# Sixteen experts of a routed stage written out in a row, their bounds read two experts ahead

### What does this kernel compute?

```python
xn = _layernorm(x, axis=-1)
s = _L0_attn_ref(xn, Wq, Wk, Wv, Wu, Wo)
# the expert part, on x = xn.reshape(-1, 256); E = 16, I = 176
shared = _silu_and_mul(x @ shared_gate_up_w.T) @ shared_down_w.T
shared = shared * jax.nn.sigmoid(x @ sgate_w.T)
routing_weights = jax.nn.softmax(x @ gate_w.T, axis=-1)
topk_w, topk_ids = jax.lax.top_k(routing_weights, 4)
def body(acc, ew):
    w13_e, w2_e, e = ew
    coef = jnp.sum(jnp.where(topk_ids == e, topk_w, 0.0), axis=-1)
    h = _silu_and_mul(x @ w13_e.T)
    return acc + (h @ w2_e.T) * coef[:, None], None
sparse_out, _ = jax.lax.scan(body, zeros, (w13, w2, arange(16)))
out = x_in + s * silu(shared + sparse_out)
```

### What does the change do?

The loop over pairs of experts goes: on TensorE, VectorE and ScalarE the sixteen experts are written out one behind the other. The two register loads that stood ahead of an expert's first tile go too. Three bounds are read ahead of the stage, and bound e + 3 is read in expert e, on TensorE between the second and the third group of products of its first tile, on the other two engines behind the first tile. The loop over the other tiles of an expert stays, as do the programs of SyncE and GpSimd.

```diff
@@ over_experts and expert_tiles @@
-        def over_experts(body):
-            body(0, 0, True)
-            def pairs(eng):
-                with eng.Fori(0, E // 2 - 1) as j:
-                    for p in (1, 0):
-                        body(j * 2 + 2 - p, p, False)
-            return pairs
-
-        def expert_tiles(eng, e, first_tile, next_tile):
-            f = route["first"]
-            g0 = eng.value_load(f[0:1, bass.ds(e, 1)], min_val=0, max_val=NTILE - 5)
-            g1 = eng.value_load(f[0:1, bass.ds(e + 1, 1)], min_val=1, max_val=NTILE - 4)
+        def bound(eng, e):
+            return eng.value_load(route["first"][0:1, e:e + 1], min_val=0, max_val=NTILE - 4)
+
+        def expert_tiles(eng, bounds, e, first_tile, next_tile):
+            g0, g1 = bounds[e], bounds[e + 1]
             first_tile(g0)
+            if len(bounds) == e + 3 and e + 3 <= E:
+                bounds.append(bound(eng, e + 3))
             with eng.If(g1 > g0 + 1):
                 with eng.Fori(g0 + 1, g1) as g:
                     next_tile(g)
@@ ScalarE (VectorE likewise, with its own tile) @@
+                bounds = [bound(act, e) for e in range(3)]
                 high_x(0)
-                def expert(e, p, first):
-                    expert_tiles(act, e, lambda g: tile(g, not first), tile)
-                over_experts(expert)(act)
-                expert(E - 1, 1, False)
-                tiles = act.value_load(route["first"][0:1, E:E + 1], min_val=1, max_val=NTILE - 4)
-                result(tiles - 1)
+                for e in range(E):
+                    expert_tiles(act, bounds, e, lambda g: tile(g, e > 0), tile)
+                result(bounds[E] - 1)
@@ TensorE @@
-                def up(g, p, down_before=None):
+                def up(g, p, down_before=None, meanwhile=None):
...
                     def between(c):
                         if c == 1:
                             transpose(g + 1)
+                        if c == 0 and meanwhile is not None:
+                            meanwhile()
                         if c == 2 and down_before is not None:
                             down(g - 1, down_before)
...
+                bounds = [bound(pe, e) for e in range(3)]
                 transpose(0)
-                def expert(e, p, first):
+                for e in range(E):
+                    p = e % 2
                     def first_tile(g):
                         pe.wait_ge(w_ready, e + 1)
-                        up(g, p, None if first else 1 - p)
+                        up(g, p, 1 - p if e else None, lambda: bounds.append(bound(pe, e + 3)) if e + 3 <= E else None)
                     def next_tile(g):
                         up(g, p, p)
-                    expert_tiles(pe, e, first_tile, next_tile)
-                over_experts(expert)(pe)
-                expert(E - 1, 1, False)
-                tiles = pe.value_load(route["first"][0:1, E:E + 1], min_val=1, max_val=NTILE - 4)
-                down(tiles - 1, 1)
+                    expert_tiles(pe, bounds, e, first_tile, next_tile)
+                down(bounds[E] - 1, 1)
```

More of the change, by code:

```diff
@@ L1392, in tile @@
                     ffn.low0(nc, dve, g, 0)
+                bounds = [bound(dve, e) for e in range(3)]
                 dve.wait_ge(landed, 16)
@@ L1398, in _ @@
                 copy_rows(1)
-                def expert(e, p, first):
-                    expert_tiles(dve, e, tile, tile)
-                over_experts(expert)(dve)
-                expert(E - 1, 1, False)
+                for e in range(E):
+                    expert_tiles(dve, bounds, e, tile, tile)
             @block.tensor
```

### What did one profiled run look like?

The page is one execution under the profiler, slowest core; times in us unless marked ns, Lnnn a source line. Parts: engine busy times, 40 slices in busy tenths (PEclk is TensorE's granted clock), DMA queues, the critical chain, the costliest instruction groups (busy, mean ns, idle before and its releaser), DMA issues. The chain is left out here.

```text
span 718.8 us, 17346 instructions
## 1 busy us (share of the span) xinstructions
PE 648.1 (90%) x4516; PEld 597.4 (83%) x4517; DVE 498.2 (69%) x1299; ACT 345.8 (48%) x773; POOL 377.4 (53%) x452
## 2 busy tenths in 40 slices
PE   4899888899798899999999999999979999999970
PEld 3788777789687899999999999999968888888860
DVE  6758739458777577777777777777615676767678
ACT  3344454364534456565656565656533434343432
POOL 0957577676762033333334334433047777777760
PEclk9999999999999899999999999999989999999995
DMA  8538348464732556556566666544433565454543
GB/s 286 190 127 274 126 145 276 161 209 153 235 129 76 157 159 196 188 185 218 176 199 201 192 197 197 179 156 131 133 117 96 161 214 161 125 158 129 156 122 118
DMA packets 83914, 122.33 MB, mean 170 GB/s; under 512 B 8864, under 2 KB 67232, under 8 KB 83744
## 3 DMA queue, kind: packets, MB, share of 16 engines
q1 hardware_dynamic: 69568, 79.08, 34.3%
q0 software_dynamic: 14304, 42.75, 18.8%
HBM read 66.48 MB, written 55.31 MB: 169 GB/s over the span
## 5 line engine op out<-in xcount | busy, mean ns | idle before, releaser
L1542 POOL DMA_INDIRECT ye<-yg,row x128 | 131.4, 1027 | 71.1 <-issue 38.4
L1197 POOL CAST w_hi<-w_raw 128x256 fp32r<-128x256 f32 x70 | 31.8, 496 | 154.4 <-PE e_psD L1085 154.4
L372 POOL DMA_INDIRECT xg<-stage,row_b x64 | 63.7, 996 | 26.4 <-issue 18.9
L1097 ACT CAST e_hm_s<-e_hm 64x256 fp32r<-64x256 f32 x71 | 28.8, 406 | 97.6 <-PE e_psD L1085 97.6
L1578 ACT CAST h_hi<-h 128x512 fp32r<-128x512 f32 (+1 forms) x42 | 26.1, 620 | 68.2 <-DVE h L1599 61.8
L1111 DVE TENSOR_TENSOR e_hm<-e_psM,e_sgm 64x256 f32<-64x256 f32 x71 | 30.3, 426 | 39.7 <-ACT e_sgm L1092 38.7
L1202 POOL TENSOR_TENSOR w_lo<-w_raw,w_hi 128x256 fp32r<-128x256 f32 (+1 forms) x70 | 57.2, 846 | 1.2
L1382 DVE TENSOR_TENSOR x_lo<-e_psX,x_hi 128x512 f32 (+1 forms) x72 | 49.8, 692 | 9.2 <-ACT x_hi L1337 6.6
L1116 DVE TENSOR_TENSOR e_hm_s<-e_hm,e_hm_s 64x256 fp32r<-64x256 f32 x71 | 33.5, 472 | 29.5 <-ACT e_hm_s L1097 28.9
L1071 PE MATMUL e_psM<-x_hi,w_hi 128*128 x142 | 43.0, 303 | 8.5 <-issue 4.6
L1599 DVE TENSOR_TENSOR h<-s_psU,sg 128x512 f32<-128x512 f32 x35 | 24.1, 690 | 33.3 <-PE s_psU L1682 21.0
(11 more groups left out here) (264 smaller groups left out, 2333.1 us busy)
## 6 DMA issues: line engine op xcount, KB each, us to landing
stage<-xg SPq DMA_DIRECT2D x75, 256.0 KB, 2.8
yg<-y SPq DMA_DIRECT2D x71, 256.0 KB, 2.5
w_raw<-wffn POOLq DMA_DIRECT2D x14, 640.0 KB, 4.5
xin<-x SPq DMA_DIRECT2D x16, 256.0 KB, 4.2
yg<-zero SPq DMA_DIRECT2D x16, 256.0 KB, 4.7
xg<-zero SPq DMA_DIRECT2D x16, 256.0 KB, 2.2
w_raw<-x SPq DMA_DIRECT2D x16, 256.0 KB, 4.4
out<-w_raw SPq DMA_DIRECT2D x16, 256.0 KB, 2.7
```

Source lines behind the costliest of these rows:

```text
L372: nc.gpsimd.indirect_dma_start(xg, bass.IndirectOffsetOnAxis(ap=row_b[:, b % 2, t, k:k + 1].bitcast(mybir.dt.uint32), axis=0), xn[b][:, t, ...
L1197: last = nc.gpsimd.tensor_copy(w_hi[:, c:c + H], raw[:, c:c + H])
L1542: nc.gpsimd.indirect_dma_start(ye[:, m % YRING, s, k, :], None, yg, bass.IndirectOffsetOnAxis(ap=row4[:, tile_of(m) + s, k:k + 1].bitcast( ...
```

### What were the times without the change?

| | |
|---|---|
| time, median of 3 | 723.83 us (723.15 to 726.62) |
| time of the profiled execution | 720.49 us |
| its span in the trace | 718.8 us |
| granted TensorE clock, mean | 0.976 |
| TensorE busy | 648.1 us (90%) |
| VectorE busy | 498.2 us (69%) |
| GpSimd busy | 377.4 us (53%) |
| ScalarE busy | 345.8 us (48%) |
| first and last start of the transposes of the routed stage | 237.4 and 517.4 us |

### What happened to the run time?

New time over old: 0.9906, so faster.

The changed kernel took 716.73 us (median of four runs, 715.9 to 719.32) beside 723.49 us before: a ratio of 0.9906, with a 95% interval of 0.9877 to 0.9936. That is 6.8 us less, and by the interval 4.6 to 8.9 us.

What follows compares the result with a forecast made beforehand. The prediction took TensorE to set the pace where the change acts, with some 12 us lost at waits. Gains of 7 - 1.4 + 0.5, about 6 us, gave 718.0 us, range 713.5 to 724.5.

Steps and rivals of the forecast that it cites:

- the boundaries lose some 12 us: Routed stage: TensorE's weight loads stood still ahead of tiles' first products, 12.5 us in 23 places, taken as the bound.
- the change gets 7 of them: Boundaries between experts: of the 12 us lost about 5 stay and 7 go.
- they lose it by TensorE's own loads, address arithmetic and loop end: Expert boundaries on TensorE: first product 1.16 us after the last, not 0.12 us, about 1.04 us lost at each.
- 0.5 us for VectorE and ScalarE: The same loads leaving these two engines should shorten waits for the low part of the rows, adding 0.5 us gain.
- a boundary keeps 0.35 us: Each of fifteen expert boundaries still loses 0.35 us, since the inner loop's exit and the wait stay; about 5 us.
- a load within a tile costs TensorE 0.1 us: Bound reads moved into a tile may hold up issue: 0.1 us for each of 14, 1.4 us in all.
- the sum: Routed stage's total gain: 7 - 1.4 + 0.5, about 6 us.
- The rival: Twelve new experts' first-run code stalling TensorE 1 us each cancels the gain; 2 us in busier places, about 735 us; slower: 0.15.

### Why the prediction held on the time, and where its steps failed

The main cause of the 6.8 us is that the register loads left the boundaries between experts, and on VectorE above all. With VectorE alone reading both bounds at the boundary, and everything else as changed (but for the loads ahead of the stage, which stood behind the first work), the stage's stretch from first to last gate product was 277.4 us; with no engine reading there, 272.1 to 272.5 us; before, 280.7 us. With TensorE alone reading there it was 272.0 us. In time, on one chip, VectorE's two loads took 720.21 us and TensorE's 715.2 us, 5.0 us apart. The kernel that kept the loop over pairs of experts and only took the loads out of the boundary had a stretch of 271.2 us and took 713.57 us beside 716.73 us for the change.

- **That the boundaries lose some 12 us, and that the change gets 7 of them.** TensorE's weight loads stood still for 12.5 us before and for 4.4 us after, and the stage is 8.6 us shorter. Part of the 12.5 us, the longest wait of 2.0 us, is the start of the stage; from tile to tile 10.7 us were lost before and 2.7 us after, so 8.0 us were got where 7 had been put. The size was about right.
- **That they lose it by TensorE's own loads, address arithmetic and loop end, with 0.5 us for VectorE and ScalarE.** This step failed. The prediction read 1.04 us of issue at one boundary of TensorE's timeline and took it for the price of all fifteen. With TensorE alone reading ahead, in code written out, the losses at the boundaries were still 9.3 us of 10.7, nearly all of them waits for the low part of the rows; with VectorE alone reading at the boundary they were 8.0 us, with TensorE alone 2.3 us. The trace of before had VectorE's part in its waits, as 3.7 us in 7 places for `x_lo` (one of them, 1.7 us, the start of the stage), and VectorE was idle for 1.35 us at the boundary at 312.31 us, where 0.37 us is usual (the two rows below are this tile and the one before). Written out with the loads left where they were, the wait for issue fell from 4.6 to 0.9 us and the wait for `x_lo` rose from 3.7 to 8.4 us.

```profile
307.55 0.42 DVE L1111 TENSOR_TENSOR e_hm<-e_psM,e_sgm 64x256 f32<-64x256 f32 x1 [0.37 <-ACT e_sgm L1092]
...
312.31 0.43 DVE L1111 TENSOR_TENSOR e_hm<-e_psM,e_sgm 64x256 f32<-64x256 f32 x1 [1.35 <-ACT e_sgm L1092]
```

- **What TensorE's own part was.** It was there, but at every second boundary only. At the seven boundaries inside a pair of experts the step from the last down product to the next gate product was 0.14 to 0.17 us, but for one of 0.37 us, and VectorE's delay showed one tile later (0.57 to 0.66 us at six of the seven). At the eight where the loop over pairs starts, turns back or ends, it was 0.62 to 1.16 us, 5.3 us lost in all, and VectorE's delay was partly hidden behind it. TensorE's register loads, in the view of their line, show why, first at the 1.16 us boundary, where the last down product starts at 288.87 us, then at the one inside a pair, where it starts at 309.27 us:

```profile
L1246 PEldq TENSOR_LOAD <-first x1: 819/819/819, 288.4 to 288.4; - x1
L1246 PEldq SEQ_ASSERT  x1: 18/18/18, 289.5 to 289.5; - x1
...
L1246 PEldq TENSOR_LOAD <-first x1: 300/300/300, 308.3 to 308.3; - x1
L1246 PEldq SEQ_ASSERT  x1: 18/18/18, 308.9 to 308.9; - x1
```

  Inside a pair TensorE is done with its loads 0.2 to 0.5 us before the last down product starts; where the loop turns, 0.1 to 0.6 us after. The 1.16 us is the largest of the fifteen, with a second load of 0.82 us where 0.30 is usual. TensorE's loads without the loop's turn cost next to nothing (2.3 us of losses in all), and so did the turn without loads at the boundary (2.1 us). The loop kept with VectorE's loads alone taken out was not run.
- **That a boundary keeps 0.35 us, from a step of 0.26 us between first tile and inner loop.** The step was read in the wrong place: 301.44 us lies between the third and the fourth tile of an expert, inside the inner loop. From the first tile of that expert to its inner loop, at 293.75 us, it was 0.13 us. What the boundaries kept was 2.7 us in all and not 5.
- **That a load within a tile costs TensorE 0.1 us, 1.4 us in all.** It costs nothing that the trace shows: the step between the products on either side of it is 0.12 us. Nor did two loads at the boundary hold TensorE up in code written out. The Trainium skill, in "Advanced Engine Details and Errata", section "Engine Queue Depths", gives TensorE a queue of 64 and ScalarE and VectorE one of 8. The trace agrees in direction: with TensorE alone reading at the boundary its loads began 1.7 us before the last product ahead of it started, while VectorE's began with VectorE's last operation and appear as 0.85 us; no run here measured a depth. That VectorE can't run ahead because each of its operations waits for another engine's is argued, not shown.
- **Not in the sum at all: the three loads ahead of the stage.** VectorE's stand before its first copy of rows, TensorE's before its transposes. From the table load to the first gate product it took 5.90 us, and 3.30 us before; with the same loads behind the first work it took 3.59 us, and with TensorE's three alone ahead 5.26 us. So the change gives 2.6 us of its 8.6 us back. The sum came near the time by luck, because two misses went against each other: this cost was left out, and the 8.6 us of the stage had been put at 6.
- **The rival, that code run for the first time stalls TensorE.** It didn't happen. The instruction queues moved 28 and 30 packets and not 20 and 22, and the losses at all boundaries together are 2.7 us. But writing the code out gained nothing over the loop with the loads moved either. The Trainium skill ("Runtime: NRT & Kernel Launch", section "Instruction fetch mechanics") says that a taken branch out of the current two pages stops the engine for a fetch, and that full unrolling is preferred for it. In the kernel that kept the loop, with 20 and 21 packets, no boundary lost over 0.37 us, and the kernel took 713.57 us where the sixteen experts written out, with the first loads moved likewise, took 714.86 us. The measurement decides: in this kernel the loop costs no more than the row of experts.

What stays open: the experts written out with all loads left at the boundary took 720.1 us, 3.2 us under before (1.4 to 5.3 us by its interval), while its one trace has a stage 1.3 us longer than before's. That trace is of its slowest execution. So a part of the gain may come from writing the code out after all when the loads stay.

### What carries over to other kernels?

When engines meet at a boundary, take a common cost off all of them, and look for the one with the least room to run ahead: the busiest engine may have its own loads for nothing, while the same two loads on an engine that feeds it show. A wait that the profile puts down to "issue" on the busiest engine can hide a second one on another engine. Look at every boundary and not at the one with the largest step, find the loads themselves in the view of their source line, and run the experiment with one engine freed and its converse before the code is grown for it. And loads that are hoisted out of a loop need a place of their own: here they cost 2.3 us ahead of the first work (5.90 against 3.59 us), and at most 0.3 us behind it (3.59 against 3.30 us).

### What did the runs show of the hardware?

- A bound read into a register takes 0.6 to 0.7 us in the trace: the load itself mostly 0.30 to 0.32 us on TensorE and VectorE and about 0.28 us on ScalarE, the rest the arithmetic (0.15 us on TensorE, 0.19 us on VectorE) and the assertions that follow it. Some loads took longer, up to 0.82 us. Three of them ahead of VectorE's first copy added 2.1 us (2.55 against 0.41 us from the table load). The Trainium skill has a floor of about 600 ns for a tensor load ("DMA: Bandwidth & Descriptors", section "Latency and other measured facts"). In this trace the load alone is half of that, and only with its arithmetic and assertions comes to it; the measurement decides.
- What these loads cost depends on what is queued. Between TensorE's products they added nothing to a step of 0.12 us: two of them were done 0.5 us before the last queued product started. Ahead of TensorE's first transposes, with nothing queued, three held them up until 1.99 us after the rows were there, where 0.48 us is usual.
- The kernel before spread over 720.2 to 726.3 us in nineteen executions on one chip, and the mean granted clock of TensorE went with it: 0.976 in the quickest, at 720.21 us, and 0.965 to 0.967 in the six that took 725.8 to 726.3 us. The traces differ ahead of the routed stage: the last products before it ended at 231.4 us in the trace of before, with a granted clock of 1.00 from 100 to 150 us, and at 237.5 us in that of the kernel written out with its loads back, with 0.93 in that stretch. From 245 to 509 us the granted clock was 1.00 in that kernel and in the changed one. A few microseconds of change inside one stage are therefore read more surely from that stage's stretch than from the time.
